# Reordering the first loads and row statistics, and moving the clearing of the edge sums from GpSimd to ScalarE, in a graph-transformer layer

## What was changed

Three things move. On the queue of loads, tile 1 of x is asked for behind the first four weight pieces and the K norm weights instead of ahead of them. ScalarE and VectorE do the statistics of tile 1 behind weight piece 3 instead of ahead of piece 0, and ScalarE's square root and normalisation of that tile follow pieces 4 and 5. The eight clears of `w_acc` leave GpSimd; ScalarE writes the zeros in eight copies of 128x1024, two ahead of `v_half(1, 1)` and six behind `zero_windows(0)`, which now follows `v_half(1, 1)`.

```diff
             load_x(0)
-            load_x(1)
             load_wkv(0)
             load_wkv(1)
             load_wkv(2)
             load_wkv(3)
             sp.dma_start(knw, kn_w.partition_broadcast(P)).then_inc(knw_in, 16)
+            load_x(1)
             for m in range(4, KT):
                 load_wkv(m)
...
             pool.wait_ge(consts, 11)
-            pool.wait_ge(table_done, 1)
-            for k in range(KT):
-                pool.memset(w_acc[:, k * D:(k + 1) * D], 0.0).then_inc(acc_zero, 1)
...
             first_sqrt()
-            row_sums(1)
             wkv_part_hi(0)
-            row_root(1)
             for half in range(2):
                 xt_hi_half(0, half)
             for m in (1, 2, 3):
                 wkv_part_hi(m)
-            row_norm(1)
+            row_sums(1)
             wkv_part_hi(4)
+            row_root(1)
+            a_.wait_ge(row_sq, 2)
             k_square(0, 0)
             wkv_part_hi(5)
+            row_norm(1)
             k_relu(0, 0)
...
+            def zero_sums(k):
+                a_.activation(w_acc[:, k * D:(k + 1) * D].rearrange("p (a b) -> p a b", b=P), zeros.unsqueeze(1).to_broadcast([P, KT, P]), ACT.Copy).then_inc(acc_zero, 1)
...
             a_.wait_ge(table_done, 1)
+            for k in range(2):
+                zero_sums(k)
+            v_half(1, 1)
             zero_windows(0)
-            v_half(1, 1)
+            for k in range(2, KT):
+                zero_sums(k)
             piece_hi(halves(2)[0])
...
             first_norm()
-            row_variance(1)
             wkv_part_lo(0)
-            row_scale(1)
             for half in range(2):
                 xt_lo_half(0, half)
             for m in (1, 2, 3):
                 wkv_part_lo(m)
+            row_variance(1)
+            row_scale(1)
             wkv_part_lo(4)
```

## The computation

```python
def _L0_gnn_ref(x, nnz_weight, bias, edge_index):
    row, col = (edge_index[0], edge_index[1])
    W = jnp.zeros((OUTDIM, INDIM), dtype=nnz_weight.dtype).at[row, col].add(nnz_weight)
    return x @ W.T + bias

def _L0_mix_ref(x, W_qkv, qn_w, kn_w, W_out, b_out):
    qkv = x @ W_qkv
    q, k, v = jnp.split(qkv, 3, axis=-1)
    q = rmsnorm(q, qn_w)
    k = rmsnorm(k, kn_w)
    q, k, v = map(split_heads, (q, k, v))
    q = jax.nn.relu(q).astype(jnp.float32)
    k = jax.nn.relu(k).astype(jnp.float32)
    kv = jnp.einsum('bhnd,bhde->bhne', q, jnp.einsum('bhnd,bhne->bhde', k, v))
    out = kv / normalizer[..., None]
    return out @ W_out + b_out
...
    edge_index = jnp.stack([src, dst])
    xn = _layernorm(x, axis=-1)
    x = x + _L0_gnn_ref(xn, edge_weight, L0_gnn_bias, edge_index) + _L0_mix_ref(xn[None], ...)[0]
    x = x + _L0_ffn_ref(_layernorm(x, axis=-1)[None], ...)[0]
    return x
```

## Baseline

| | before |
|---|---|
| device time, median of three | 1016.04 us (1014.2 to 1018.6) |
| time of the profiled execution | 1016.04 us |
| its span | 1013.9 us |
| TensorE busy (matmul) | 925.2 us, 91% |
| VectorE busy | 709.1 us, 70% |
| ScalarE busy | 359.3 us, 35% |
| GpSimd busy | 181.9 us, 18% |
| DMA moved | 176.57 MB, mean 174 GB/s |
| granted TensorE clock | 0.96 of full speed |

### One profiled run, no edit

One profiled execution on the slowest core, in us unless ns is written; L12 is line 12 of the kernel. 1 busy time (PEld: TensorE's weight loads), 2 busy tenths in 40 slices (PEclk: granted clock), 3 DMA queues, 4 the chain that ended last, 5 costly groups with the idle time before them and its releaser, 6 DMA issues.

```text
span 1013.9 us, 16194 instructions
## 1 busy us (share of the span) xinstructions
PE 925.2 (91%) x5355; PEld 578.1 (57%) x5356; DVE 709.1 (70%) x1200; ACT 359.3 (35%) x613; POOL 181.9 (18%) x218
## 2 busy tenths in 40 slices
PE   4988999999999999998999999998369999999993
PEld 2655766667766654555666666665345455455551
DVE  5779999999999973378867777755545555555551
ACT  6546666665531123331122221222113333333331
POOL 1002000000010000014323322222122233323322
PEclk9999999999999999999999999999569999999996
DMA  9654667667652019910265555566359969886544
GB/s 331 208 155 156 201 217 226 185 192 221 184 202 79 22 30 282 293 42 1 66 178 149 157 155 160 160 169 206 135 217 320 321 157 262 265 259 135 124 83 62
DMA packets 89161, 176.57 MB, mean 174 GB/s; under 512 B 24824, under 2 KB 39160, under 8 KB 89088
## 3 DMA queue, kind: packets, MB, share of 16 engines
q1 hardware_dynamic: 81328, 147.50, 46.4%
q0 software_dynamic: 7776, 28.32, 12.6%
HBM read 113.63 MB, written 62.67 MB: 174 GB/s over the span
## 4 chain that ended last, share of the span: by engine, by line
PE 48%; DVE 22%; DMA 12%; issue 6%; ACT 5%; POOL 3%; SPq 2%; DVEq 1%; POOLq 0%; ACTq 0%
PE windows L1044 10%; PE bank L768 9%; PE bank L918 7%; DMA arena<-t_dram,arena 5%; DMA arena<-in_w_flat 4%; PE bank L1062 4%; PE bank L944 3%; PE bank L950 3%; DVE arena L1692 3%; DVE arena L1516 2%; DVE arena L1526 2%; PE bank L1035 2%; POOL arena L659 2%; PE windows L800 1%; PE windows L801 1%
## 5 line engine op out<-in xcount | busy, mean ns | idle before, releaser
L768 PE MATMUL bank<-arena 128*125 128x512 f16 x960 | 218.0, 385 | 6.7 <-DVE arena L1484 6.7
L768 PEld LDWEIGHTS bank<-arena 128*125 128x125 f16 x960 | 131.0, 139 | 80.7 <-DVE arena L1484 7.6
L1044 PE MATMUL windows<-arena 128*128 x648 | 150.0, 382 | 0.1
L918 PE MATMUL bank<-arena 128*128 128x416 f16 (+1 forms) x576 | 108.5, 345 | 2.2 <-DMA arena<-split_dram 2.2
L944 PE MATMUL bank<-arena 128*125 128x512 f16 x432 | 99.0, 387 | 2.9 <-ACT arena L1287 1.6
L1044 PEld LDWEIGHTS windows<-arena 128*128 128x128 f16 x648 | 63.9, 99 | 66.2 <-issue 2.3
L950 PE MATMUL bank<-arena 128*125 128x512 f16 x432 | 96.9, 382 | 0.0
L918 PEld LDWEIGHTS bank<-arena 128*128 128x128 f16 x576 | 56.0, 98 | 47.5 <-issue 3.4
L944 PEld LDWEIGHTS bank<-arena 128*125 128x125 f16 x432 | 60.1, 139 | 38.3 <-issue 4.9
L1754 DVE SCALAR_TENSOR_TENSOR arena<-arena 128x512 f16<-128x512 f32 x40 | 40.1, 1003 | 58.6 <-ACT arena L1326 58.6
L950 PEld LDWEIGHTS bank<-arena 128*125 128x125 f16 x432 | 59.6, 138 | 34.1 <-issue 1.2
(11 more groups left out here) (250 smaller groups left out, 1422.0 us busy)
## 6 DMA issues: line engine op xcount, KB each, us to landing
arena<-split_dram SPq DMA_DIRECT2D x56, 512.0 KB, 6.8
arena<-in_w_flat SPq DMA_DIRECT2D x44, 512.0 KB, 4.5
split_dram<-arena SPq DMA_DIRECT2D x88, 256.0 KB, 4.6
arena<-in_w_flat SPq DMA_DIRECT2D x40, 256.0 KB, 4.4
split_dram<-arena SPq DMA_DIRECT2D x80, 128.0 KB, 2.3
arena<-in_x SPq DMA_DIRECT2D x20, 448.0 KB
arena<-in_w_qkv SPq DMA_DIRECT2D x8, 1024.0 KB, 7.6
t_dram<-arena SPq DMA_DIRECT2D x10, 448.0 KB
```

The costliest lines, as they stand in the source:

```text
L768: mm = pe.matmul(bank[b][0:TT, :], xt[:, l, k, tok(i)], wkv[:, r, k, c0:c0 + 512], start=(k == 0 and n == 0), stop=(k == KT - 1 and n == 2))
L918: mm = pe.matmul(bank[u % 3][:, 0:n], wq[h][:, l, k, :], xt[:, r, k, a:a + n], start=(k == 0 and c == 0), stop=(k == KT - 1 and c == 2))
L1044: mm = pe.matmul(bank[6][:, :], rowT[s][:, l, k, :], arena16[:, bass.ds(off + (r * KT + k) * 512, 512)], start=(k == 0 and c == 0), stop=( ...
```

## Measured

Slower: a run takes 0.76% more time than it did.

The changed kernel took 1023.36 us, the median of 8 runs (1019.49 to 1029.0); the kernel before took 1015.3 us beside it (8 runs, 1012.93 to 1019.46). The ratio is 1.0076, with a 95% interval of 1.0047 to 1.0104. In a second comparison on another occasion it was 1.0049 (1.0026 to 1.0072). By these two ratios the kernel is slower by 5.0 and 7.7 us; their intervals together go from 2.6 to 10.6 us.

The account below looks back on a forecast made before the run. TensorE was taken to wait for the others at both places, with TensorE and VectorE nearly full afterwards. 1016.0 - 1.2 + 3.6 = 1018.4 us; the stated forecast was 1018.2 us, range 1012.5 to 1022.0 us.

Parts of the forecast that it names:

- a gain of 1.2 us at the start: First weight matmul about 2 us earlier, of which some 1.2 us are left when tile 0 is done.
- a loss of 3.6 us at the clears: VectorE's first product of tile 2 moves from 82.56 to about 86.1 us, behind ScalarE's clears; the delay stays.
- 4.86 us of idle time: ScalarE's idle time before its ReLU at 83.28 us, set against 7.6 us of clears; memsets make 1.48 us of it.
- pieces 4 to 7 of the weights only 0 to 1.5 us later: At the start: estimated delay of these splits, with tile 1's statistics and normalisation now between pieces 3 and 6.
- A loss of clock: At tile 2's delay: a longer pause of TensorE may also cost a little granted clock; no size given.

Follow-up runs that it names:

- The start alone: Tile 1's late load and its statistics behind piece 3, clears left on GpSimd, against the kernel before: 1016.57 against 1015.91 us, ratio 1.0018 (0.999 to 1.0045).

## Looking back

### Why the prediction missed

The forecast was 1018.2 us, with a range of 1012.5 to 1022.0 us, as the sum of a gain of 1.2 us at the start and a loss of 3.6 us at the clears. The kernel took 1023.36 us, 0.76% more than before, beyond the range and beyond 0.5%.

- **The main cause of the loss is the eight clears on ScalarE, and the prediction named it rightly.** With four of the eight copies put back on GpSimd in the changed kernel, 1022.32 us became 1016.26 us, the time of the kernel before (1016.06 us). The copies, 7.8 us together (2.00 us for two and 5.78 us for six), stand in ScalarE's program order ahead of the square on which VectorE's first product of tile 2 depends. With the eight clears alone moved, that product came 11.42 us behind the last step of the edge tables instead of 7.90 us, TensorE waited 6.16 us instead of 2.7 us for the clear of the next PSUM windows, and the kernel took 3.6 us more (2.0 to 5.1). Four copies alone left the product 7.63 us behind the tables, so the cost begins only where the slack is used up. The Trainium skill, in "Perfetto Trace Analysis", section "Tensor Engine Instruction (MATMUL, LD_WEIGHTS)", says that the execution queues of ScalarE, VectorE and GpSimd are strictly first in, first out; by that rule, a copy that nothing needs yet still holds up the square behind it, and the traces agree, with VectorE's wait of 4.92 us ending on that square.
- **The prediction's 3.6 us for the clears came true, but its working leaves a gap.** It set 7.6 us of copies against 4.86 us of idle time, which gives 2.7 us, and said that 1.48 us of that idle time were due to the memsets, which would give 4.2 us. The traces show the slack that counts: before the change 4.81 us lay between the start of the square and the product, after it 0.75 us, so 4.1 us of the 7.6 us by which the square was delayed cost nothing.
- **The step that failed was the term of the start, a gain of 1.2 us.** The first matmul did come 2.19 us earlier. But the prediction put pieces 4 to 7 of the weights only 0 to 1.5 us later, since as many bytes stood ahead of the fifth piece as before. It did not ask when tile 1 itself would land, now that its load stood behind four pieces and the K norm weights. ScalarE waited 2.39 us for it, until 22.06 us, its statistics took until 25.04 us, and the fifth piece was split 2.47 us later than before. TensorE used up the 2.19 us, paused for 3.89 us, and ran from 30 to 34 us at a granted clock of 0.57. The last step of the edge tables started 2.3 us later than before; in four executions with the late load it started at 76.28 to 77.19 us, in three with the old start at 73.33 to 74.66 us. With the load left early and only the statistics moved, the fifth piece was split 0.76 us later than before, inside the estimate, and the step started at 73.74 us: the late load is what costs.
- **How much of that the device time shows is open.** The start alone took 1.8 us more by its ratio (1.0 us less to 4.6 us more), and the changed kernel with only four clears on ScalarE took 0.6 us less than before (2.3 us less to 1.0 us more). In the trace of the start alone the 2.5 us at the product were 2.3 us near 493 us and 0.9 us at the last matmuls. So neither a gain nor a loss of the start is resolved at the end of the kernel, and the clears are the only part whose cost stands clear of the spread.
- **A loss of clock was mentioned by the prediction and not put into the sum; the trace has one, and its share is not settled.** From 470 to 490 us the granted clock was 0.83 after the change and 0.91 before, and between 463 and 493 us the shift between the two traces grew from 5.31 to 6.78 us. The second execution of the changed kernel lost as much there (4.57 to 6.06 us), while the start alone and the clears alone lost nothing. Another 1.1 us of the 8.7 us between the profiled spans came between 719 and 994 us; its cause was not followed. Against this, the second comparison gave 5.0 us for the whole change, which its two parts (1.8 and 3.6 us) make up. Whether the two parts together cost more than their sum stays open.
- **The range was too narrow for its centre.** It allowed 3.8 us above the forecast, while the sign of the start's term rested on a landing time that was not worked out.

### What to carry to other kernels

Before work is moved to a less busy engine, look at how long that engine is idle just ahead of the instruction others wait for: 4.86 us of idle time took in four copies of 1 us without a loss at the next product, and eight made it 3.5 us later. When a load is moved behind others on a queue that is already the limit, work out when it will land and what stands behind its first use in program order; a gain at the first matmul is worth nothing if the engine runs dry 12 us later.

### What the runs showed of the hardware that was not expected

Executions of unchanged code differ in the first 35 us by about a microsecond, by the moment at which the clock rises from 1.2 to 2.4 GHz. In the kernel before, TensorE's weight loads followed each other every 0.43 us until 22.14 us and about every 0.21 us from then on; in the one with four clears on ScalarE, whose code is the same up to there, the faster pace began at 19.66 us. The first 72 weight matmuls took 18.70 and 17.50 us, and TensorE's transposes of tile 1 started at 34.66 and at 33.53 us.

Later on, too, the same code ran at different clocks. From 385 to 405 us and from 470 to 490 us the granted clock was 0.91 in the kernel before and 1.00 in the one with only the order of the statistics changed, which is the same code there; across each of the two stretches the second gained 1.6 to 1.7 us. What makes the clock fall in one execution and not in another was not found.

The distance between two points on one chain (7.90 us in three kernels, 11.41 to 11.42 us in three others) repeated within 0.01 us, and so tells causes apart that the times of whole kernels, which spread over 4 to 14 us, do not.
